# Attention and spline feed-forward on eight cores: the order of the first loads and units, and deeper buffers in gate/up

## What was changed

It has four parts.

- First stage: all 16 value units come first, the key and query units of head 0 behind them. TensorE turns pages 0, 1 and 2 before the first three units. Pages 0 and 1 are requested at once, page 2 behind the first quarter of the value weights, page 3 behind the third. The weights of head 0 are requested in four parts, at the sixth, eighth, tenth and twelfth normalized page, not whole at the fifth, and those of head 1 at the sixteenth. The scaled bias is computed after page 3 and not ahead of page 0. ScalarE and VectorE evict a turned page behind the normalization of the next.
- Heads 3, 7 and 11: the value units stand at other places among the key and query units.
- Head 12: the loads of output weights wait until the last two probabilities turned by DMA have landed, and are spread over more steps.
- Gate/up: taps are requested four groups ahead; `gact` has eight buffers and eight semaphores; the down stage's scatters use four of these.

```diff
-        if p == 7:
-            units.append(("k", 0, 0))
-        if p == 11:
-            units.append(("q", 0, 0))
+    units += [("k", 0, 0), ("q", 0, 0)]
...
-            units += own[:1] + values[:2] + own[1:] + following + values[2:]
+            units += own[:1] + values[:1] + own[1:3] + values[1:2] + own[3:] + following + values[2:]
...
-            ("gact", 4 * 1024, BF16), *[(f"gtp{i}", 768, F32) for i in (1, 2)],
+            ("gact", 8 * 1024, BF16), *[(f"gtp{i}", 768, F32) for i in (1, 2)],
...
-                            if p in (1, 2):
-                                y.wait_ge(wv0_ld[p], 16)
+                            if p == 2:
+                                y.wait_ge(wv0_ld[0], 16)
+                            if p == 3:
+                                y.wait_ge(wv0_ld[2], 16)
...
-                        g.wait_ge(norm, 5)
-                        load_wqk(g, 0)
-                        g.wait_ge(norm, 13)
+                        for k in range(4):
+                            g.wait_ge(norm, 6 + 2 * k)
+                            load_wqk_part(g, 0, k)
+                        g.wait_ge(norm, 16)
                         load_wqk(g, 1)
...
-                        v.wait_ge(bias_ld, 16)
-                        v.tensor_scalar(bq[:, :], bqkv[:, 0:16], SCALE, None, ALU.mult).then_inc(bq_ev, 1)
...
-                            if p >= 2:
-                                evict(p - 1)
...
-                            if p == 0:
-                                evict(0)
+                            if p < 3:
+                                evict(p)
+                            elif p == 3:
+                                v.wait_ge(bias_ld, 16)
+                                v.tensor_scalar(bq[:, :], bqkv[:, 0:16], SCALE, None, ALU.mult).then_inc(bq_ev, 1)
+                            else:
+                                evict(p - 1)
...
-                            if p >= 2:
-                                evict(p - 1)
                             s.wait_ge(stat, 7 * p + 7)
...
-                            if p == 0:
-                                evict(0)
+                            if p != 3:
+                                evict(p if p < 3 else p - 1)
...
-                        transposes(0)
-                        n = units(0, 0)
-                        transposes(1)
-                        for p in range(2, 16):
+                        for p in range(3):
+                            transposes(p)
+                        n = 0
+                        for p in range(3):
+                            n = units(p, n)
+                        transposes(3)
+                        for p in range(4, 16):
                             transposes(p)
                             n = units(p - 1, n)
...
+                                    for m in (n - 2, n - 1):
+                                        g.wait_ge(turned_ld[m % 3], 16 * (by_dma(m) + 1))
-                                if i == 3:
+                                if i == 4:
                                     g.wait_ge(av_mm, 8 * 12)
                                 g.wait_ge(s_mm, scores_edge(n))
-                                for k in ((0, 1, 2), (3, 4, 5), (6, 7), (), (), (), (), ())[i]:
+                                for k in ((0, 1), (2, 3), (4, 5), (6, 7), (), (), (), ())[i]:
                                     load_wo_part(1, k)
-                                for k in ((), (), (), (0, 1), (2, 3), (4, 5), (6,), (7,))[i]:
+                                for k in ((), (), (), (), (0, 1), (2, 3), (4, 5), (6, 7))[i]:
                                     load_wo_part(0, k)
...
-            scat = ring("scat", 4)
+            scat = ring("scat", 8)
...
+                    group_taps(3)
                     for g in range(NGG):
+                        if g + 4 < NGG:
+                            group_taps(g + 4)
                         if g + 3 < NGG:
-                            group_taps(g + 3)
                             group_mask(g + 3)
...
-                                             in_=at[:, r % 4 * 1024:r % 4 * 1024 + 1024], in_offset=None
-                                             ).then_inc(scat[r % 4], 16)
+                                             in_=at[:, r % 8 * 1024:r % 8 * 1024 + 1024], in_offset=None
+                                             ).then_inc(scat[r % 8], 16)
...
-                        if r >= 4 and n % 2 == 0:
-                            v.wait_ge(scat[r % 4], 16 * (r // 4))
-                        c0 = r % 4 * 1024 + n % 2 * 512
+                        if r >= 8 and n % 2 == 0:
+                            v.wait_ge(scat[r % 8], 16 * (r // 8))
+                        c0 = r % 8 * 1024 + n % 2 * 512
```

More of the change, by code:

```diff
@@ L742, in _ @@
                         s.activation(mv[1][:, 2:3], csb[:, 2:3], AF.Sqrt, bias=EPS, scale=1.0)
-                        s.wait_ge(bias_ld, 16)
-                        s.wait_ge(bq_ev, 1)
                         done = 0
@@ L762, in _ @@
                         evict(15)
+                        s.wait_ge(bias_ld, 16)
+                        s.wait_ge(bq_ev, 1)
                         for n in range(done, FIRST):
@@ L1375, in build_program @@
                 "td_ev", "z_mm", "za_ev", "zv_ev", "c_mm", "l_ev", "r_ev", "b_mm", "s_ev", "a_ev")
-            scat = ring("scat", 4)
+            scat = ring("scat", 8)
+            SCATTERED = 16 * len(range(4, 2 * NGG, 8))
             act_ld = [ring(f"act_ld{tg}_", 8) for tg in range(2)]
@@ L1382, in build_program @@
                 "dtd_ev", "dc_mm", "dl_ev", "dr_ev", "raw_mm", "y_mm", "ya_ev", "yv_ev")
-            ysc = ring("ysc", 4)
+            ysc = scat[4:8]
             f_ld, f_st = ring("f_ld", 6), ring("f_st", 2)
@@ L1542, in load_y @@
                         for j in range(4):
-                            y.wait_ge(ysc[j], 16 * 4 * (tg + 1))
+                            y.wait_ge(ysc[j], SCATTERED + 16 * 4 * (tg + 1))
                         for k in range(4):
@@ L1600, in _ @@
                     y.wait_ge(rest_st, 16 * len(short))
-                    for j in range(4):
-                        y.wait_ge(scat[j], 16 * NGG // 2)
+                    for j in range(8):
+                        y.wait_ge(scat[j], 16 * len(range(j, 2 * NGG, 8)))
                     for z in range(8):
@@ L2007, in rows_out @@
                         if k >= 4:
-                            s.wait_ge(ysc[k % 4], 16 * (k // 4))
+                            s.wait_ge(ysc[k % 4], SCATTERED + 16 * (k // 4))
                         if tg == 1 and g >= 2:
@@ L2160, in rows_out @@
                         if k >= 4:
-                            v.wait_ge(ysc[k % 4], 16 * (k // 4))
+                            v.wait_ge(ysc[k % 4], SCATTERED + 16 * (k // 4))
                         if tg == 1 and g >= 2:
```

## The program it belongs to

```python
x = x + _layernorm(_attn(_layernorm(x), w_qkv, b_qkv, w_out, b_out))   # 16 heads of 128, causal
x = x + _layernorm(_ffn(_layernorm(x), gate_cp, up_cp, down_cp))
...
def _ffn(h, gate_cp, up_cp, down_cp):
    gate_w = spline_reconstruct(gate_cp, 8192, 2048)      # about 1 control point for 128.9 weights
    up_w = spline_reconstruct(up_cp, 8192, 2048)
    down_w = spline_reconstruct(down_cp, 2048, 8192)
    inter = silu(h @ gate_w.T) * (h @ up_w.T)
    return inter @ down_w.T
```

## The kernel as it stood

| | before |
|---|---|
| time, median of 3 (lowest, highest) | 1340.98 us (1340.96, 1392.39) |
| the profiled execution's own time | 1335.77 us |
| its span, slowest core (all cores) | 1334.2 us (1321.3 to 1334.2) |
| TensorE, VectorE, ScalarE, GpSimd busy | 88%, 53%, 42%, 17% |
| granted TensorE clock, core 6 | 0.968 |
| first scores of head 0 start | 123.27 us |
| gate/up: first and last load of group matrices | 933.4 and 1086.1 us |

### Profiler output for the unedited kernel

How to read it: one execution, slowest core, us unless ns; L and a number is a source line. 1 busy time by engine, 2 the same in 40 slices (tenths; PEclk the granted TensorE clock), 3 DMA queues, 4 the chain that set the end, 5 groups by cost and what they waited for, 6 DMA issues and landing times. The chain is left out here.

```text
span 1334.2 us, 22111 instructions; the slowest of 8 cores (1321.3 to 1334.2 us)
## 1 busy us (share of the span) xinstructions
PE 1172.8 (88%) x6620; PEld 581.2 (44%) x6744; DVE 702.0 (53%) x1240; ACT 557.8 (42%) x737; POOL 231.1 (17%) x245
## 2 busy tenths in 40 slices
PE   2879999999999999999899998955988876899882
PEld 1444455545555455554455554422333323353442
DVE  2562444444444434444455565882878775344463
ACT  2664433333333333333443352443767655242233
POOL 0000100001000010000110022430434352131242
PEclk9899999999999999999999999987999999999996
DMA  8754844568446484564857587982778866887277
GB/s 192 209 187 91 134 70 69 87 91 136 72 75 98 77 134 74 89 91 70 120 101 126 98 148 254 255 272 68 213 236 279 270 204 201 294 292 252 88 274 268
DMA packets 228784, 211.98 MB, mean 159 GB/s; under 512 B 157472, under 2 KB 192160, under 8 KB 222784
## 3 DMA queue, kind: packets, MB, share of 16 engines
q1 hardware_dynamic: 202656, 154.96, 43.8%
q0 software_dynamic: 26016, 55.59, 21.6%
HBM read 164.89 MB, written 42.21 MB: 155 GB/s over the span
## 5 line engine op out<-in xcount | busy, mean ns | idle before, releaser
L643 PE MATMUL pq<-x2T,wqk 128*128 128x512 bf16 x1508 | 354.2, 379 | 1.3
L1075 ACT ACTIVATE probs<-pscore,nmax 128x256 bf16<-128x256 f32 (+7 forms) x128 | 156.2, 1220 | 255.5 <-DVE nmax L1103 243.8
L643 PE MATMUL pq<-wvsb,x2T 128*128 128x512 bf16 x984 | 234.3, 383 | 3.1 <-DVE x2T L704 1.0
L643 PEld LDWEIGHTS pq<-x2T,wqk 128*128 128x128 bf16 x1536 | 145.8, 98 | 158.3 <-issue 0.3
L1103 DVE TENSOR_REDUCE nmax<-pscore 128x1 f32<-128x256 f32 (+7 forms) x128 | 173.8, 1358 | 32.7 <-DVE pscore L1098 23.5
L643 PEld LDWEIGHTS pq<-wvsb,x2T 128*128 128x128 bf16 x1024 | 99.1, 99 | 112.5 <-issue 6.2
L1098 DVE TENSOR_TENSOR pscore<-pscore,hidesb 128x256 f32<-128x256 f32 x128 | 55.1, 431 | 136.6 <-PE pscore L941 134.0
L610 POOL DMA_DIRECT2D wqk<-wqk x56 | 29.7, 530 | 478.3 <-PE pscore L944 191.9
L1126 DVE RECIPROCAL rsum<-pout 128x1 f32<-128x1 f32 x128 | 21.5, 168 | 164.2 <-PE pout L1000 164.2
L2132 DVE TENSOR_TENSOR gact<-gsil,pu 128x512 bf16<-128x512 bf16 x136 | 91.5, 683 | 25.8 <-ACT gsil L1981 9.4
L1981 ACT ACTIVATE gsil<-pg 128x512 bf16<-128x512 f32 x136 | 81.5, 607 | 30.1 <-PE pg L1781 25.7
(11 more groups left out here) (164 smaller groups left out, 1451.4 us busy)
## 6 DMA issues: line engine op xcount, KB each, us to landing
xt<-x_row SPq DMA_DIRECT2D x16, 1024.0 KB, 6.6
act<-act_d SPq DMA_DIRECT2D x16, 1024.0 KB, 8.8
wqk<-wqk POOLq DMA_DIRECT2D x56, 256.0 KB, 5.2
xtD<-x_row SPq DMA_DIRECT2D x8, 1024.0 KB, 6.1
xmid<-xtD SPq DMA_DIRECT2D x8, 1024.0 KB, 6.2
gtp<-g_tp SPq DMA_DIRECT2D x34, 240.0 KB, 5.4
wvsb<-wv POOLq DMA_DIRECT2D x24, 256.0 KB, 5.3
dlr<-d_lr SPq DMA_DIRECT2D x8, 768.0 KB, 8.8
```

The source lines that it names most:

```text
L643: mm = t.matmul(pq[bank(n)][:, :], lhs, rhs, start=(hc == 0), stop=(hc == 15))
L1075: s.activation(P[n % 2][:, 0:w], ps[:, 0:w], AF.Exp, bias=nm[:, n % 2:n % 2 + 1], scale=1.0).then_inc(p_ev, 1)
```

## Expected

The prediction took TensorE to bound nearly everything, at 88% of the span. Its terms, 12 + 3 + 9 = 24 us less 2 for collisions, gave 1341 - 22 = 1319 us, range 1307 to 1334.

## On the chip

The edit saved 1.5% of the run time.

| | before | after |
|---|---|---|
| median of 4 (lowest, highest) | 1366.68 us (1340.96, 1483.53) | 1349.53 us (1317.61, 1469.32) |
| ratio, 95% interval | 1 | 0.9847 (0.981 to 0.9883) |
| the profiled execution's own time | 1335.77 us | 1317.61 us |
| its span, slowest core (all cores) | 1334.2 us (1321.3 to 1334.2) | 1316.0 us (1306.0 to 1316.0) |
| TensorE, VectorE, ScalarE, GpSimd busy | 88, 53, 42, 17% | 89, 53, 42, 18% |

Times the 1340.98 us of the kernel before the ratio gives 1320.5 us, 20.5 us less. Of the changed kernel these executions took 1317.61, 1319.43, 1321.69 and 1322.84 us.

What follows compares the result with a forecast made beforehand.

Steps and rivals of the forecast that it cites:

- First stage, forecast 12 us: Start to first scores of head 0: TensorE's late start and two stalls shrink, so first scores come 12 us earlier than 123.27.
- the three first units of values back to back: First stage: the three units run in one piece once pages 0 to 2 and value weights are in, some 5 us sooner.
- a stall between pages: First stage: loading head 0's weights in four parts removes TensorE's 5.6 us idle time between pages, from 67.2 to 72.8.
- the slow matmuls around it: First stage: the half-clock matmuls that go with the 5.6 us stall are removed too, 3 us more.
- an exposed eviction: End of first stage: key and query units behind page 15 expose an eviction before the first scores, 1 us back.
- Gate/up, forecast 9 us: Gate/up: earlier taps and eight buffers cover VectorE's waits, 7.3 us for taps and 5.6 for scatters; 9 us gained.
- Heads, forecast 3 us: Heads: 3 us in the sum, for the 2.8 us gap before head 12's value product.
- The step at head 12: Head 12: the 2.8 us gap goes, as the last turns no longer share DMA engines with the output weights.
- The allowance of 2 us for new collisions: Whole kernel: 2 us subtracted from the gain for loads that now collide elsewhere.
- The other side: Saturated DMA engines delay first-stage pages 1 us each; gate/up's wait only moves to the scatter's own rate: 1345 us.

## Looking back

### Why the prediction's terms were wrong though its total came near

**The main cause.** The kernel got faster by 1.5%, 20 us (ratio 0.9847, 0.981 to 0.9883), and most of it comes from gate/up: that stage took 175.4 us before and 163.1 us after in the mean of eight cores. With the gate/up part alone put into the kernel before, the stage took 163.2 us and the kernel 1327.72 and 1325.98 us, beside 1339.3. VectorE had waited for two kinds of DMA, the taps' loads and the scatters, 5.3 and 5.5 us in the mean; with taps requested earlier and eight activation buffers both waits are gone but for 1.9 and 0.3 us on two cores. Neither edit does it alone: eight buffers alone gave 0.9992 of before, taps alone 0.9959, and the wait that was left grew (with eight buffers alone to 10.5 us for taps in the mean, with taps alone to 7.0 us for scatters).

**The total.** It was forecast at 1319 us, a ratio of 0.984, and a change within 2% had been given 0.66. The executions took 1317.6 to 1322.8 us. The sum came out by luck, by errors that cancelled: 12 us for a first stage that gave 1.1, against 9 for 12.3 in gate/up and 3 for 5.3 in the heads, and 2 us taken off for collisions that are not shown.

**First stage, forecast 12 us, measured 1.1 in the mean and 2.7 between the slowest cores.** This is the step that failed. The forecast added 5 us for the three first units of values back to back, 5.6 us for a stall between pages and 3 us for the slow matmuls around it, and took 1 us back for an exposed eviction (12.6 us, written as 12). Three things were wrong.

First, the early start was not kept. The first page is turned 5.1 us sooner in the mean (at 13.4 us, not 18.5) and the third 3.9 us. But before, one of the first three units was done by 27 us while pages were awaited; after, all three stand behind the third page, 11.5 us in one piece. The fifth page is turned at 47.8 us before and 47.9 after. While TensorE runs that piece the next page is not turned, VectorE, whose program evicts that page ahead of its next statistics, waits, and so every core has a new gap of 2.5 us of TensorE ahead of the sixth page, turned at 54.8 us where it was 52.5. With the first unit moved between the second and the third page alone, the sixth page was turned at 51.5 us, the first scores came 3.5 us earlier in the mean, 115.0 against 118.5 us, and the kernel took 1313.5 to 1318.6 us; its ratio to the kernel before, 0.9796 (0.9707 to 0.9886), overlaps that of the changed kernel.

Second, the stall was read on the slowest core alone. TensorE stood 4.9 to 5.6 us there on cores 1, 2, 5 and 6 but 1.2 to 1.7 us on the other four, whose first scores started at 115.1 to 116.6 us already.

Third, splitting the weights took a part of these gaps and not the whole. From the sixth page to the first scores TensorE's gaps fell from 5.5 to 2.3 us in the mean and the stretch from 67.1 to 63.7 us; cores 1, 3, 4 and 6 still waited 1.3 to 4.6 us for pages. With an eighth of these weights' bytes no core waited for a page from 30 to 112 us, these gaps were gone and all cores had their first scores by 117.5 us. The 1 us taken back did not come either: the gap before the first scores is 1.2 us before and 1.3 after.

**Gate/up, forecast 9 us, measured 12.3.** Mechanism right, size off. The forecast took the 12.9 us of waits on the slowest core and cut them to 9, because TensorE had work ahead. It had not enough to count: the stage's time went by the sum of the two waits. That sum was 10.8 us in the mean of the cores before, 10.5 with eight buffers alone (stage 175.4 us, as before), 7.0 with taps alone (171.1) and under 0.1 with both (163.2). In these groups VectorE is busy 142 of 164 us and TensorE 150. TensorE's granted clock also rose from 0.97 to 0.99 and its busy time fell by 2.5 us between the slowest cores; what that is worth no run separates. With taps alone the clock was 1.00 on the slowest core, and the stage took 173.1 us there. That one wait would take the place of the other was not foreseen; the forecast named both edits and did not say what either would bring alone.

**Heads, forecast 3 us, measured 5.3.** The step at head 12 came as forecast: TensorE's wait for the last turned probabilities, 2.8 us on the slowest core and 1.8 in the mean, is on no core of the changed kernel. What the forecast left out are the value units moved in heads 3, 7 and 11: three waits of 1.0 us of the scores for the query's eviction, one in each of these heads, are gone on all eight cores. The two make 4.9 us; waits for turned probabilities in other heads grew by 0.5 us. No run separates the two parts; the places of the waits in the traces do. With the first stage and the heads changed and gate/up as before the heads took 678.8 us, 4.1 less, so 4 to 5 us is what is shown.

**The allowance of 2 us for new collisions.** The profile after has 1.5 us more in the projection and 1.4 in the down stage. Two further kernels that hold the whole change, one with the first unit moved and one with fewer bytes of weights, took 104.6 and 104.3 us in the projection (before 104.6) and 197.9 and 197.7 in the down stage. There the kernels with a part of the change, or none, took 196.4 to 197.8. So it is not shown that the change costs anything in these stages.

**The other side** did not come: there was no slower first stage, and gate/up did not turn to the scatter's own rate, since no scatter was waited for after. With taps alone it went that way in part: the waits for scatters grew from 5.5 to 7.0 us.

### What to carry to other kernels

- When an engine waits in turn for two streams, deepening one may bring nothing: here 0.0 and 4.3 us alone, 12.2 together. Look for the second wait before judging the first fix, and test both. The sum of the waits, 10.8, 10.5, 7.0 and 0.0 us, told the outcome of each.
- Starting a stage earlier is worth only what the work behind can keep: put ready work into the gaps between arrivals, count what the old order had already done by then, and ask which engine waits while the work runs in one piece.
- Read a stage on every core before pricing its gap. The slowest core's 5.6 us was 1.2 to 1.7 us on half of the chip.
- Read where in the kernel a wait stands, and not only its total. The wait for turned probabilities was 2.8 us on one core before and 3.5 us on another after, and yet the one that the change aimed at was gone on all eight.

### What was not expected of the hardware

- The spread of gate/up between cores vanished with the waits: 172.6 to 178.9 us before, 162.9 to 163.5 us with both edits in the kernel before, though the cores still start that stage up to 16 us apart. With no DMA waited for, the cores take the same time.
- The first stage has early and late cores, with first scores at 115.1 to 123.4 us before, and which are late differs between kernels with the same first stage: 1, 2, 5, 6 in the profile of before, 1, 3, 5, 7 with the taps alone. With an eighth of head 0's weights the spread was 115.7 to 117.5 us. What sets which cores are late was not tried.
- The Trainium skill, page "Perfetto Trace Analysis", section "Identifying Performance Opportunities", says that the same gap repeated on an engine that should be busy can mean too few buffers. For the scatters it holds: with eight activation buffers in place of four no core waited for one. The runs add to it: the gaps were 2 to 7 in 34 groups of each kind, more buffers alone only turned them into gaps of the other kind, and the gaps for taps went with the same three buffers, by an earlier request.
